# Token mixer: sums in two banks, products three batches ahead, rows normalised by ScalarE

## What was changed

- The sums are split: `dens` makes the denominators of both row tiles in bank 5, `nums` the numerators in bank 4, each four matmuls of 256 columns. `dens(b+2)` is made at the end of step b, `nums(b+1)` behind `turn(b)`.
- The products run three batches ahead: step b of TensorE is now `turn(b)`, `nums(b+1)`, `project(b)`, `qkv_products(b+3)`, `dens(b+2)`.
- A second input buffer `xt0` takes the batches 0 and 2; `load_x(1)` moves forward in SyncE's queue, behind the mask, and waits for nothing.
- (hp - mean) * rstd moves from VectorE to ScalarE as Identity with a scale and a bias: VectorE makes -mean (`nmu`), GpSimd `shift` = nmu * rstd, ScalarE's `norm(b-1)` runs in step b behind `copy_yt(b)`, and `exps` goes ahead of `copy_yt`. The last `norm(7)` stands ahead of `rows_round(0)`.
- VectorE's first `divide(0)` goes ahead of `weigh(1)`.
- In the attention stage `ffn_weights()` goes behind `phi(0, 1)`.
- `setup` counts its two steps on one semaphore.

```diff
@@ sync
+                if isinstance(b, int) and b in (0, 2):
+                    ge(sp, qkv_done, b // 2)
+                    sp.dma_start(xt0[0:F], xs).then_inc(x0_in, 16)
+                    return
+                if not isinstance(b, int) or b == 3:
+                    sp.wait_ge(qkv_done, b if not isinstance(b, int) else 2)
                 sp.dma_start(xt[0:F], xs).then_inc(x_in, 16)
...
+            load_x(1)
             sp.dma_start(draw[:], row_broadcast(ins["decay_log"], HA)).then_inc(gam_in, 16)
...
             load_flat(0)
-            load_x(1)
...
             load_x(2)
-            with sp.Fori(3, B) as b:
+            load_x(3)
+            load_flat(1)
+            with sp.Fori(4, B) as b:
                 load_x(b)
                 load_flat(b - 2)
@@ tensor
+            def sums(b, part):
+                for t in range(2):
+                    for s in range(2):
+                        mm = nc.tensor.matmul(ps[:, 4 + part, t * D:(t + 1) * D], ewt[:, s, t * P:(t + 1) * P],
+                                              nk[:, b % 2, s, part * D:(part + 1) * D], start=s == 0, stop=s == 1)
+                return mm
+
+            def dens(b):
                 if isinstance(b, int) and b == 0:
                     pe.wait_ge(ew_ready, 1)
+                else:
+                    pe.wait_ge(y_steps, b * 2 + 1)
+                pe.wait_ge(exps_done, b + 1)
+                sums(b, 1).then_inc(den_done, 1)
+
+            def nums(b):
                 pe.wait_ge(ekv_done, b + 1)
-                pe.wait_ge(exps_done, b + 1)
                 ge(pe, y_done, b)
...
+                sums(b, 0).then_inc(nd_done, 1)
...
+            def step(b, third, second):
+                turn(b)
+                nums(b + 1)
+                project(b)
+                if third:
+                    qkv_products(b + 3)
+                if second:
+                    dens(b + 2)
+
+            qkv_products(0)
+            dens(0)
+            nums(0)
+            qkv_products(1)
+            dens(1)
+            qkv_products(2)
+            step(0, True, True)
+            with pe.Fori(1, B - 3) as b:
+                step(b, True, True)
+            step(B - 3, False, True)
+            step(B - 2, False, False)
+            turn(B - 1)
+            project(B - 1)
@@ scalar
+            def norm(b):
+                act.wait_ge(rstd_done, 2 * b + 2)
+                ge(act, gain_steps, 2 * b)
+                for t in range(2):
+                    last = nc.scalar.activation(hn[:, t, :], hp[:, t, :], ACT.Identity, bias=shift[:, t, :],
+                                                scale=rstd[:, t, :])
+                last.then_inc(hn_done, 1)
...
-                if s3:
-                    copy_yt(b)
                 if s1:
                     exps(b + 2)
                 if s3:
-
+                    copy_yt(b)
+                    if not isinstance(b, int) or b:
+                        norm(b - 1)
...
             skewed(act, step, (rates, decays, None, lambda: rows_norm(nc, g, act, 0)))
+            norm(B - 1)
             rows_round(nc, g, act, 0)
@@ vector
-                dve.wait_ge(nd_done, b + 1)
+                dve.wait_ge(den_done, b + 1)
...
                 ge(dve, turned, b)
-                nc.vector.tensor_tensor(y[:], ps[:, 4:6, 0:D], rden[:], ALU.mult).then_inc(y_done, 1)
+                dve.wait_ge(nd_done, b + 1)
+                nc.vector.tensor_tensor(y[:], ps[:, 4, :].rearrange("p (t f) -> p t f", t=2), rden[:], ALU.mult
+                                        ).then_inc(y_done, 1)
...
+                nc.vector.tensor_scalar(nmu[:], mv[:, :, 0:1], -1.0, None, ALU.mult)
                 nc.vector.tensor_scalar(ve[:], mv[:, :, 1:2], LN_EPS, None, ALU.add).then_inc(var_done, 1)
                 if isinstance(b, int) and b == B - 1:
                     rows_split(nc, g, dve, 0)
-                dve.wait_ge(rstd_done, b + 1)
-                ge(dve, gain_steps, 2 * b)
-                for t in range(2):
-                    last = nc.vector.tensor_scalar(hn[:, t, :], hp[:, t, :], mv[:, t, 0:1], rstd[:, t, :],
-                                                   ALU.subtract, ALU.mult)
-                last.then_inc(hn_done, 1)
...
+                if isinstance(b, int) and b == -1:
+                    divide(0)
+                    weigh(1)
+                    return
@@ gpsimd
+                pool.wait_ge(rstd_done, 2 * b + 1)
+                nc.gpsimd.tensor_tensor(shift[:], nmu[:], rstd[:], ALU.mult).then_inc(rstd_done, 1)
@@ attention_and_ffn, vector
-                if b == -1:
-                    ffn_weights()
                 if is_batch(n):
                     phi(n, 0)
                 if is_batch(b):
                     split_y(b)
                 if is_batch(n):
                     phi(n, 1)
+                if b == -1:
+                    ffn_weights()
```

More of the change, by code:

```diff
@@ L118, in token_mixer @@
         xt = sb("a_xt", [F + 1, H0, L])
+        xt0 = sb("a_xt0", [F + 1, H0, L])
         xfl = sb("a_xfl", [P, 2, D])
@@ L133, in token_mixer @@
         rstd = sb("a_rstd", [P, 2, 1])
+        nmu = sb("a_nmu", [P, 2, 1])
+        shift = sb("a_shift", [P, 2, 1])
         lgam = sb("a_lgam", [P, HA])
@@ L142, in token_mixer @@
         x_in = sem("a_x_in")
+        x0_in = sem("a_x0_in")
         xf_in = sem("a_xf_in")
@@ L152, in token_mixer @@
         nd_done = sem("a_nd_done")
+        den_done = sem("a_den_done")
         y_done = sem("a_y_done")
@@ L234, in qkv_products @@
             def qkv_products(b):
-                ge(pe, x_in, 16 * b + 16)
+                x = xt0 if isinstance(b, int) and b in (0, 2) else xt
+                if isinstance(b, int) and b in (0, 2):
+                    pe.wait_ge(x0_in, 8 * b + 16)
+                    pe.wait_ge(filled, 1)
+                elif isinstance(b, int) and b == 1:
+                    pe.wait_ge(x_in, 16)
+                else:
+                    pe.wait_ge(x_in, 16 * b - 16)
                 if isinstance(b, int) and b == 0:
-                    pe.wait_ge(filled, 1)
                     pe.wait_ge(w_in, 16)
@@ L256, in turn @@
                 mm.then_inc(turned, 1)
-            def sums(b):
+            def sums(b, part):
[5 more added lines that the diff above has]
+            def dens(b):
                 if isinstance(b, int) and b == 0:
                     pe.wait_ge(ew_ready, 1)
+                else:
+                    pe.wait_ge(y_steps, b * 2 + 1)
+                pe.wait_ge(exps_done, b + 1)
+                sums(b, 1).then_inc(den_done, 1)
+            def nums(b):
                 pe.wait_ge(ekv_done, b + 1)
-                pe.wait_ge(exps_done, b + 1)
                 ge(pe, y_done, b)
-                for t in range(2):
[L265 to L268, removed]
+                sums(b, 0).then_inc(nd_done, 1)
             def project(b):
@@ L343, in _ @@
         def _(dve):
+            nc.vector.memset(xt0[F:F + 1], 1.0)
             nc.vector.memset(xt[F:F + 1], 1.0).then_inc(filled, 1)
@@ L378, in norm @@
                 ge(dve, hn_done, b)
+                ge(dve, rstd_done, 2 * b)
                 nc.vector.tensor_tensor(hp[:].rearrange("p t f -> p (t f)"), ps[:, 7, :],
@@ L484, in setup @@
     with ExitStack() as ctx:
-        zeroed = ctx.enter_context(nc.semaphore("zeroed"))
         block = ctx.enter_context(nc.Block())
@@ L490, in _ @@
             nc.gpsimd.memset(g["mhalf"][:], -0.5)
-            nc.gpsimd.memset(g["ident"][:], 0.0).then_inc(zeroed, 1)
-            pool.wait_ge(zeroed, 1)
+            nc.gpsimd.memset(g["ident"][:], 0.0).then_inc(g["ident_ready"], 1)
+            pool.wait_ge(g["ident_ready"], 1)
             nc.gpsimd.affine_select(out=g["ident"][:], in_=g["ident"][:], compare_op=ALU.not_equal,
```

19 lines of the change are left out of this document (4 added, 15 removed).

## What the kernel has to compute

```python
q, k, v = proj(Wq), proj(Wk), proj(Wv)     # 'nclh,dc->ndlh' + bias, as rows of 4*64 = 256 features
ew = exp(w_bias * local_mask)              # 256 x 256
ek = exp(k)
num = einsum('ts,nsd->ntd', ew, ek * v)
den = einsum('ts,nsd->ntd', ew, ek)
y = sigmoid(q) * num / den
h = y @ out_w + out_b + flatten(x)
out = (h - mean(h)) * rsqrt(var(h) + 1e-5) * ln_g + ln_b
# then: concat text, and h + attention(layernorm(h)), h + ffn(layernorm(h)), ...
```

## Baseline

| | us |
|---|---|
| median of 3 runs | 694.28 (693.92 to 697.61) |
| profiled execution | 695.29 |
| its span, first to last instruction | 693.5 |
| PE busy in it | 578.4 (83%) |
| DVE busy | 446.0 (64%) |
| ACT busy | 259.8 (37%) |
| POOL busy | 212.9 (31%) |

### Profiler output for the unedited kernel

How to read it: one execution, slowest core, us unless ns; L and a number is a source line. 1 busy time by engine, 2 the same in 40 slices (tenths; PEclk the granted TensorE clock), 3 DMA queues, 4 the chain that set the end, 5 groups by cost and what they waited for, 6 DMA issues and landing times. The chain is left out here.

```text
span 693.5 us, 10750 instructions
## 1 busy us (share of the span) xinstructions
PE 578.4 (83%) x3633; PEld 460.5 (66%) x3633; DVE 446.0 (64%) x1062; ACT 259.8 (37%) x545; POOL 212.9 (31%) x291
## 2 busy tenths in 40 slices
PE   4889857789999999988988967652999799999883
PEld 4566535658686768777777755331779699998782
DVE  1388897576877777778887868548768442232156
ACT  1512212335262636354554434500431055555410
POOL 2336455121010111011111112833101377777600
PEclk9999986799999999999999986565899899999997
DMA  6211011100000000000000051401200133333376
GB/s 198 88 46 46 30 61 47 46 1 1 1 1 1 2 1 1 1 1 1 1 1 1 1 172 56 115 0 46 76 17 1 38 99 107 102 106 100 94 226 197
DMA packets 27441, 36.97 MB, mean 53 GB/s; under 512 B 4542, under 2 KB 22783, under 8 KB 27391
## 3 DMA queue, kind: packets, MB, share of 16 engines
q1 hardware_dynamic: 23166, 24.78, 11.7%
q0 software_dynamic: 4224, 11.54, 5.3%
HBM read 25.95 MB, written 10.35 MB: 52 GB/s over the span
## 5 line engine op out<-in xcount | busy, mean ns | idle before, releaser
L611 PE MATMUL ps<-b_x_hi,wa_hi 128*128 128x288 f32 x192 | 59.8, 311 | 7.0 <-DVE w1raw L1307 3.0
L1532 POOL TENSOR_TENSOR c_rstd<-c_ve,mhalf 128x2 f32<-128x2 f32 (+2 forms) x20 | 13.4, 671 | 154.5 <-DVE c_ve L510 154.5
L2460 DVE TENSOR_TENSOR w1raw<-ps,w1raw 128x192 f32<-128x192 f32 x43 | 15.4, 358 | 68.6 <-ACT w1raw L2261 67.0
L612 PE MATMUL ps<-b_x_lo,wa_hi 128*128 128x288 f32 x192 | 58.3, 303 | 0.0
L613 PE MATMUL ps<-b_x_hi,wa_lo 128*128 128x288 f32 x192 | 58.0, 302 | 0.0
L2520 POOL DMA_INDIRECT kv<-x_rows,r_src_i x43 | 41.7, 970 | 28.4 <-DVE r_src_i L2382 11.1
L2147 PE MATMUL ps<-w,w1raw 96*128 x172 | 44.7, 382 | 1.2 <-ACT w1raw L2273 1.2
L1578 POOL TENSOR_TENSOR w1raw<-w1raw 128x288 f32<-128x288 f32 x16 | 15.3, 978 | 97.7 <-DVE w1raw L1307 97.7
L1168 ACT CAST b_y_hi<-b_yt 128x256 fp32r<-128x256 f32 x32 | 12.8, 399 | 86.5 <-DVE b_yt L1289 86.5
L611 PEld LDWEIGHTS ps<-b_x_hi,wa_hi 128*128 128x128 f32 x192 | 37.6, 196 | 10.0 <-DVE w1raw L1307 4.4
L1301 DVE TENSOR_TENSOR w1raw<-ps,decay 128x1024 f32<-128x1024 f32 x32 | 38.6, 1206 | 7.9 <-PE ps L967 7.9
(11 more groups left out here) (380 smaller groups left out, 1614.6 us busy)
## 6 DMA issues: line engine op xcount, KB each, us to landing
d_x_hi<-y_rows SPq DMA_DIRECT2D x18, 256.0 KB, 4.1
w1raw<-in_W_t SPq DMA_DIRECT2D x8, 384.0 KB, 5.9
x_rows<-w1raw SPq DMA_DIRECT2D x6, 384.0 KB, 2.5
a_xt<-in_x_t SPq DMA_DIRECT2D x8, 256.0 KB, 3.4
a_xfl<-in_x_flat SPq DMA_DIRECT2D x8, 256.0 KB, 2.7
out<-hres SPq DMA_DIRECT2D x16, 128.0 KB, 3.7
w<-in_W_t SPq DMA_DIRECT2D x8, 192.0 KB, 4.1
w1raw<-in_Ws_t SPq DMA_DIRECT2D x1, 768.0 KB, 10.5
```

The costliest lines, as they stand in the source:

```text
L611: nc.tensor.matmul(out, x_hi, w_hi, start=start, stop=False)
L612: nc.tensor.matmul(out, x_hi, w_lo, start=False, stop=False)
```

## On the chip

The kernel now needs 3.3% less time.

The changed kernel took 673.84 us in the median of 4 runs (671.95 to 674.46), the kernel before 694.81 beside it (693.92 to 697.61): a ratio of 0.967 [0.963, 0.971], 21.0 us less. A second series of 6 runs gave 671.76 (668.62 to 674.5), ratio 0.965 [0.961, 0.969]. The forecast was 674. The profiled execution of after is the fastest of its four.

A forecast was written before the change was run, and what follows sets the result against it. It took VectorE and TensorE taking turns as the bound, with 2.47 us of normalisation and wait per step. Mixer -15.4, tail +0.8, moved weights -5.9 gave 674.8 from 695.29, median 674; own range 671 to 678, wider 666 to 682.

The forecast's parts named there:

- The step: Mixer's steady step: falls from 9.70 or 10.80 us, set by VectorE, to TensorE's own 8.4 us.
- the cut into 256 columns: Mixer's sums on TensorE: 16 passes of 256 columns cost the same as 8 of 512, 3.46 against 3.44 us.
- The opening: Mixer's start: clock falls behind TensorE's 1.3 us gap, products of batch 2 take 5.49, turn(1) at 40.1 instead of 40.98.
- Rival 1: Mixer's opening: the clock holds in the gap, turn(1) at 36.4 instead of 40.1, time 670; chance 0.28.
- Turn(5) to turn(7): Mixer's last two steps: VectorE leads again, 5.0 plus 8.3 us, turn(7) at 87.0 against 102.41 before.
- The tail: Mixer's end: queueing on ScalarE and VectorE makes root to last gain 3.5 us instead of 2.65, +0.8 (bounds 0.3 and 2).
- The moved weights: Attention stage's first batch: ffn_weights behind phi(0,1) starts the denominators' matmuls at 136.9 instead of 142.82, -5.9 us.
- The sum: Whole kernel: -15.4 + 0.8 - 5.9 = -20.5 us on 695.29 gives 674.8, said as a median of 674.
- The earlier loads: Opening: weights go out some 4.5 us sooner, ahead of input 2, which is wanted only at 24.0; cost nothing.
- Rival 2: Mixer's step stays VectorE's, near 9.7 us, time 686; chance 0.20 shared with the give-back rival and half-gains.
- Rival 3: The lower clock stays through the mixer, steps of 17.8 us, time 726; chance 0.03 in part, 0.04 ending slower.
- Rival 4: Mixer ends earlier but the next stage gives it back, leaving 688; chance 0.20 shared with the VectorE-step rival and half-gains.

The follow-up runs named there:

- e3: Kernel before with only the normalisation moved to ScalarE, sums in one piece and products two batches ahead: 690.28 us, ratio 0.991.
- e4: Changed kernel with the normalisation back on VectorE; split sums, products three ahead, early load and moved weights kept: 682.22 us, ratio 0.980.
- e1: Changed kernel with ffn_weights() back ahead of phi(0, 0) in the attention stage: 677.74 us, ratio 0.974 to the kernel before.
- e5: Changed kernel, unchanged, timed and profiled a second time: 671.76 us.
- e9: Changed kernel with the denominators of b+2 ahead of the products of b+3 in every step: 674.77 us, ratio 0.969 to the kernel before.
- e8: Changed kernel with ScalarE's end reordered: rows_norm(0) behind the copy of y(7), norm(7) behind rows_round(0) and rows_norm(1): 670.83 us, ratio 0.964 to the kernel before.
- e6: Changed kernel with two unused copies on ScalarE ahead of the exponentials of batch 1, lengthening TensorE's opening hole to 2.30 us: 675.22 us in one run.
- e10: Changed kernel with the products of batch 2 ahead of the denominators of batch 1 in TensorE's opening: 676.31 us in one run.
- e2: Kernel before with ffn_weights() moved behind phi(0, 1) as the only edit: 690.23 us, ratio 0.989.
- e7: Kernel before with four unused matmuls of 64 columns ahead of each turn of the loop, mostly filling TensorE's hole: 695.92 us, ratio 0.999.

## Afterwards

### Why the prediction was right, and where it was not

**The step: right in kind and nearly in size.** VectorE's 2.47 us left the queue and y comes 2.25 ahead of the turn; 3.5 were forecast, but den starts 1.2 behind the turn and not 0.1, as the weighing stands ahead of it there. The step is 8.22, not 8.4: the turn costs 0.44 to the next group's start, products 2.60. Four steps took 32.9 (36.27 to 69.16) where 33.6 were forecast. That the cut into 256 columns is free is shown: 1.73 from one half to the next group in both kinds of row. e3 (9.16) and e4 (8.3 to 11.1) show that neither part gives this step alone.

**The opening: the step that failed.** "I take that row: denominators of 1 until 24.0, products of 2 at 5.49 until 29.5, turn 1.0, numerators 3.4, projection 1.75, products 2.7, denominators 1.75: turn(1) at 40.1". It came at 36.27; products of 2 took 2.77, the turn 0.60 and the numerators 1.89. Rival 1, with a chance of 0.28, had this stretch: turn(1) at 36.4, the projection held for ScalarE's decay tables to 30.2; measured 30.14. Two things were wrong in the forecast. Whether the clock falls behind a hole of 1.27 is not certain: it held in after, e1, e4, e5 and e9 and fell in e8. And where it falls, the low level begins in the group right behind the hole; the forecast let the denominators run fast and put the low level on the products, the turn and the numerators behind them, some 4.9 us more than at the high level (5.49, 1.0 and 3.4 against 2.77, 0.50 and 1.73). For the products it took the length of products that stood behind a wait of 3.73. The windows read 1.00 for that stretch (14.74 to 20.02), as for the other long groups ahead of 25 us, so the profile's clock does not bear out that this row is one at the low level; only its length, twice 2.77, speaks for it. In e8 the fall cost 1.1 on the denominators (3.07 against 1.97) and 0.6 on the products, 1.7 in all, which is also what a slow step of the earlier trace rows costs (10.11 - 8.41). In e6 it cost 1.6 on the denominators alone. Of either, some 1.3 is hidden, because the projection waits for ScalarE anyway. So even with the fall, turn(1) is at 36 to 37. Only e10's order comes to the forecast's 40, by other terms.

The Trainium skill, page "TensorE: Matmul & The Clock Gate", section "Why this matters for your kernels", advises against idle stretches of TensorE, but only against longer ones than any of these. The opening of after agrees with it (1.27, clock high); e8 (1.27, clock low), e3's slow step (0.74) and the earlier trace rows (1.30) do not: here shorter holes lower the clock too, in part of the cases.

**Turn(5) to turn(7): 14.65, not 13.3.** The weighing of 7 waits 0.89 for its exponentials, and turn(5) to turn(6) takes 5.6 instead of the 5.0 forecast. `rows_sums(0)` stands directly ahead of den(7) in either kernel, but takes 2.28 us of VectorE's time now and took 1.60 before: one instruction in it takes 0.83 instead of 0.17, and turn(6) to turn(7) is 9.0 instead of 8.3. The first two rows are after, the third is before:

```profile
77.69 1.27 POOL L479 TENSOR_TENSOR a_xb<-a_xfl,a_outb 128x512 f32<-128x512 f32 x1
78.15 0.83 DVE L560 TENSOR_SCALAR b_nmu<-b_mv 128x3 f32<-128x3 f32 x1
...
97.42 0.17 DVE L509 TENSOR_SCALAR b_nmu<-b_mv 128x3 f32<-128x3 f32 x1
```

With the shorter steps the stretch from turn(1) to turn(7) is 0.6 longer than forecast.

**The tail: +1.3, not +0.8, inside its bounds (0.3 to 2).** The queueing of split behind round behind norm(7) is as forecast: 93.14, 94.14, 95.00, the last gain done at 97.34. What the forecast missed is the copy of y(7) behind `rows_norm(0)`. e8 takes both away and the tail is then 0.4 shorter than before.

**The moved weights: right in the trace.** -6.0 against -5.9; the denominators 20.6 behind the block's start against 21.5. At the first denominators e1 and e2 show 6.3 and 6.7; what is left of it later is 4.0 to 5.9 in e1 and 0.5 to 5.7 in e2.

**The sum** was right in part by accident. On the profiled execution it was 2.8 short: 3.8 in the opening and 0.1 in the weights, less 0.6 in the steps and 0.5 in the tail. Rival 1's sum, 674.8 - 3.7 = 671.1, is nearer to that execution's 671.95; the medians of the two series, 673.84 and 671.76, lie one at either. The times alone can't tell the forecast from rival 1; turn(1) in the trace does, for rival 1. The earlier loads, put at nothing, cost nothing at the products of 2, which start at 24.16 without a wait.

**The other rivals.** Rival 2 (the step stays VectorE's) is e4's picture, not after's. Rival 3 (the low clock through the mixer) did not occur in any run; the windows of after's steps show 1.00. Rival 4 (the next stage gives it back) did not either: VectorE's marks in the later batches are 21.7 to 24.1 earlier than before, and 23.3 at the end.

### What to carry to other kernels

Price the two ends of a software pipeline by themselves: in the traces, relieving two queues gave 0.5 and 0.0 alone and 5.7 together in the last steps, though the medians don't confirm that; and an order that was free in the steady step cost 1.5 us in the last ones (e9). Behind a hole, let the low clock begin with the group that stands right there, and price it by a slow step of the same trace (1.6 to 1.7 here as a rule, but 2.9 in e7's last steps and 3.4 in e10) rather than by a group behind a much longer wait. Give it a chance rather than a certainty, and then look for a wait of another engine that hides it.

### What the runs showed of the hardware that was not expected

- Holes of equal length ahead of TensorE's work don't always have equal effect. Behind 1.27 us in the opening the granted clock stayed at 1.00 in five executions and fell in one (0.72 over the two groups behind it); behind 0.74 in e3 it fell at one turn of four; in e4 it was 1.00 behind 0.91 and 0.72 behind 0.90; behind 0.40 to 0.42 (e7) it did not fall in any. What decides between equal holes stays open.
- The same fp32 products take 5.46 from the first to the last at the kernel's start and 2.77 later, and the windows read 1.00 for either; four transposes take 0.60 or 0.66 without a hole and 0.66 to 1.1 behind one, not in the order of its length (0.66 and 1.10 behind 0.74 in e3, 1.11 and 0.88 behind 4.91 in after and e8).
- A VectorE instruction on 128x3 values took 0.83 us at the mixer's end, and one on 128x2 values 1.25 at 86.75 in after, against 0.16 to 0.17 elsewhere. GpSimd was in a 128x512 instruction when either started, and they ended 0.02 and 0.03 behind it (78.96 and 87.97). So it is in all twelve traces: the 20 such small instructions of the mixer that took more than 0.3 us each ended 0.02 to 0.04 us behind a GpSimd instruction that was running when they began, and the one of before that took 0.17 (97.42) fell between two of GpSimd's. That they wait for it is what this suggests; no run was made to try it.
